# Gate logits of two of four tiles on GpSimd, with the gates at the start of their own chunk

### What does this kernel compute?

```python
xf = x.reshape(-1, D)                            # x is the layer norm of the residual, D = 128, E = 8
logits = xf @ gate_w.T + gate_b
ms = jnp.mean(logits * logits, axis=-1, keepdims=True)
logits = logits * jax.lax.rsqrt(ms + eps) * rms_w
gates = jax.nn.softmax(logits / TEMPERATURE, axis=-1)
g, idx = jax.lax.top_k(gates, TOP_K)             # TOP_K = 1
...
norm_g = masked / (masked + 1e-06)               # masked is g
h = jax.nn.gelu(jnp.einsum('nd,edh->neh', xf, w1) + b1, approximate=False)
y = jnp.einsum('neh,ehd->ned', h, w2) + b2
out = (y * norm_g[:, None, None]).sum(axis=1)
```

### What does the change do?

For chunks 1 to 15, the gate logits of tiles 0 and 1 are no longer made on TensorE. GpSimd multiplies the normalized tokens (broadcast over the 8 experts) by the gate weights (broadcast over the partitions by one transfer), 128 x 1,024 products for each tile, adds upper to lower halves twice (1,024, then 512 results), and VectorE sums the remaining 32 terms of each logit. `gate_in`, `gate_max` and GpSimd's `gates` move from the end of the chunk before to k = 0 and 1 of their own chunk. Chunk 0 keeps its logits and its order.

```diff
@@ -187,6 +187,10 @@
         b1_rows = sb("b1_rows", [HC, P], F32)
         b1_col = sb("b1_col", [P, HC], F32)
         gw = sb("gw", [E, D], F32)
+        gw_rows = Pr[0][:, 0:E * D].rearrange("p (e d) -> p e d", d=D)
+        ROWS = CT // 2
+        terms = Pr[1][:, 0:ROWS * E * D].rearrange("p (n d) -> p n d", d=D)
+        products = [Pr[1][:, E * D * k:E * D * k + E * D].rearrange("p (e d) -> p e d", d=D) for k in range(ROWS)]
         gw_parts = sb("gw_parts", [P, 2, E], F32R)
         gate_rows = sb("gate_rows", [1, 2, E], F32)
         b2_rows = sb("b2_rows", [E, D], F32)
@@ -200,6 +204,7 @@
         euler = sb("euler", [P, CT * E], F32)
         xn2 = xx[:, :, :].rearrange("p a (s d) -> p (a s) d", d=D)
         yT = On[:, 0:2, :].rearrange("p a q -> p (a q)")
+        lg_rows = sb("lg_rows", [P, CT // 2, E], F32)
         lg = sb("lg", [P, CT, E], F32)
         lg2 = sb("lg2", [P, CT, E], F32)
         ms = sb("ms", [P, CT], F32)
@@ -218,6 +223,8 @@
         sum_banks = [banks[1], banks[0]]
         last_banks = [bank_y, banks[1]]
 
+        rows_summed = sem("rows_summed")
+        gw_rows_in, products_done, lg_rows_done = sem("gw_rows_in"), sem("products_done"), sem("lg_rows_done")
         b1_in, gw_in, b2_in = sem("b1_in"), sem("gw_in"), sem("b2_in")
         small_ready, gwh_done, small_done, w_hi_done, w_lo_done = [sem(n_) for n_ in
             ("small_ready", "gwh_done", "small_done", "w_hi_done", "w_lo_done")]
@@ -330,7 +337,7 @@
                         stack_q(i + 2, *turn(r, u, 2))
                 batches(sp, step)
                 spread_sums(B - 1)
-
+                sp.dma_start(Pr[0][:, 0:E * D], gate_w.rearrange("e d -> (e d)").unsqueeze(0).to_broadcast([P, E * D])).then_inc(gw_rows_in, 16)
 
                 def chunk_step(c, r, u, more):
                     if not more:
@@ -464,10 +471,26 @@
                 gate_exp(0)
                 divide(B - 1)
 
+                def row_logits(c):
+                    pool.wait_ge(gw_rows_in, 16)
+                    pool.wait_ge(xn2_done, c + 1)
+                    if after(c, 2):
+                        pool.wait_ge(bias_added, c)
+                    for k in range(ROWS):
+                        pool.tensor_tensor(products[k], xn2[:, k, :].unsqueeze(1).to_broadcast([P, E, D]), gw_rows,
+                                           ALU.mult).then_inc(products_done, 1)
+                    pool.wait_ge(products_done, (ROWS + 1) * c - 1)
+                    pool.tensor_tensor(terms[:, :, 0:D // 2], terms[:, :, 0:D // 2], terms[:, :, D // 2:D], ALU.add).then_inc(products_done, 1)
+                    pool.wait_ge(products_done, (ROWS + 1) * c)
+                    pool.tensor_tensor(terms[:, :, 0:D // 4], terms[:, :, 0:D // 4], terms[:, :, D // 4:D // 2],
+                                       ALU.add).then_inc(lg_rows_done, 1)
+
                 def chunk_step(c, r, u, more):
+                    if after(c, 1):
+                        gates(c)
                     if more:
                         rsqrt_var(c + 1, 1 - u)
-                        gates(c + 1)
+                        row_logits(c + 1)
                 chunks(pool, chunk_step)
 
             @block.scalar
@@ -746,10 +769,18 @@
 
                     dve.wait_ge(lg_ready, c + 1)
                     parts = bank_x(c)[:, 0:CT * 2 * E].rearrange("p (j a e) -> p j a e", a=2, e=E)
-                    dve.tensor_tensor(lg2[:, :, :], parts[:, :, 0, :], gate_bc[:, 0:1, :].to_broadcast([P, CT, E]),
+                    first = ROWS if after(c, 1) else 0
+                    some = slice(first, CT)
+                    if first:
+                        dve.wait_ge(lg_rows_done, c)
+                        dve.tensor_reduce(lg_rows[:, :, :].rearrange("p j e -> p (j e)"), terms[:, :, 0:D // 4], axis=AX.X,
+                                          op=ALU.add).then_inc(rows_summed, 1)
+                        dve.wait_ge(rows_summed, c)
+                        dve.tensor_tensor(lg[:, 0:first, :], lg_rows[:, :, :], gate_bc[:, 0:1, :].to_broadcast([P, first, E]), ALU.add)
+                    dve.tensor_tensor(lg2[:, some, :], parts[:, some, 0, :], gate_bc[:, 0:1, :].to_broadcast([P, CT - first, E]),
                                       ALU.add).then_inc(bias_added, 1)
                     dve.wait_ge(bias_added, c + 1)
-                    dve.tensor_tensor(lg[:, :, :], lg2[:, :, :], parts[:, :, 1, :], ALU.add).then_inc(fv, 1)
+                    dve.tensor_tensor(lg[:, some, :], lg2[:, some, :], parts[:, some, 1, :], ALU.add).then_inc(fv, 1)
                     dve.wait_ge(fv, 6 * c + 2)
                     dve.tensor_tensor(lg2[:, :, :], lg[:, :, :], lg[:, :, :], ALU.mult).then_inc(fv, 1)
                     dve.wait_ge(fv, 6 * c + 3)
@@ -914,10 +945,10 @@
                             gate_out(c, u)
                         if more and k == 11:
                             low_x(c + 1, 1 - u)
-                        if more and k == 13:
-                            gate_in(c + 1)
-                        if more and k == 14:
-                            gate_max(c + 1)
+                        if k == 0 and after(c, 1):
+                            gate_in(c)
+                        if k == 1 and after(c, 1):
+                            gate_max(c)
                         low_hidden(c, k)
                 chunks(dve, chunk_step)
                 last_bias(0)
@@ -1085,7 +1116,7 @@
 
                 def logits(c, u):
                     pe.wait_ge(xlo_done, c + 1)
-                    for k in range(CT):
+                    for k in range(ROWS if after(c, 1) else 0, CT):
                         tok = slice(k * P, k * P + P)
 
                         at = k * 2 * E
```

### What did one profiled run look like?

How to read it: one execution, slowest core, us unless ns; L and a number is a source line. 1 busy time by engine, 2 the same in 40 slices (tenths; PEclk the granted TensorE clock), 3 DMA queues, 4 the chain that set the end, 5 groups by cost and what they waited for, 6 DMA issues and landing times.

```text
span 975.1 us, 26345 instructions
## 1 busy us (share of the span) xinstructions
PE 948.9 (97%) x8890; PEld 789.3 (81%) x8890; DVE 790.6 (81%) x3291; ACT 642.4 (66%) x996; POOL 533.8 (55%) x512
## 2 busy tenths in 40 slices
PE   7899999999999999999999999999999999999998
PEld 6778888888888888888888778888888888888886
DVE  4789999999999999999998856777777777777775
ACT  3155646565565646555564567888888888888886
POOL 2166877878687777768686755333333333333330
PEclk9699999999999999999999999999999999999999
DMA  5455555646465555646455410000000000000000
GB/s 141 99 145 130 147 144 138 161 120 176 119 159 132 132 150 124 154 122 145 114 131 128 106 30 16 12 12 11 11 11 11 11 11 11 11 11 11 11 12 22
DMA packets 80224, 81.43 MB, mean 84 GB/s; under 512 B 12180, under 2 KB 67508, under 8 KB 80116
## 3 DMA queue, kind: packets, MB, share of 16 engines
q1 hardware_dynamic: 71140, 63.23, 25.0%
q10 hardware_dynamic: 8976, 16.81, 7.3%
HBM read 7.64 MB, written 4.19 MB: 12 GB/s over the span
## 4 chain that ended last, share of the span: by engine, by line
PE 71%; DVE 18%; issue 5%; ACT 2%; DMA 1%; POOL 1%; SPq 1%; ACTq 0%; DVEq 0%; POOLq 0%
PE bank L1110 18%; PE scores_q L1103 14%; DVE scores_q L692 10%; PE bank L1039 5%; PE scores_k L1103 5%; PE bank L1050 4%; DVE qmax L692 4%; PE scores_q L1010 4%; PE scores_q L1013 3%; PE scores_k L1023 3%; PE bank L992 3%; DVE q_lo L676 3%; PE bank L1058 2%; ACT q_hi L522 2%; PE bank L976 1%
## 5 line engine op out<-in xcount | busy, mean ns | idle before, releaser
L692 DVE CUSTOM_DVE_ANT_0 scores_q<-scores_q,mask 128x128 f32<-128x128 f32 x1008 | 323.9, 392 | 19.1 <-PE scores_q L1010 17.5
L786 DVE TENSOR_TENSOR Qstack<-probs,Qstack 128x512 fp32r<-128x512 f32 x256 | 179.5, 702 | 104.3 <-ACT probs L574 102.1
L551 ACT ACTIVATE probs<-scores_k 128x1536 f32<-128x1536 f32 x126 | 183.1, 1453 | 59.2 <-PE scores_k L1025 57.3
L1110 PE MATMUL bank<-Qstack,w_hi 128*128 128x512 f32 x512 | 202.5, 396 | 1.4 <-DVE Qstack L786 1.3
L397 POOL TENSOR_SCALAR_AFFINE_SELECT probs<-probs 128x512 f32<-128x512 f32 x256 | 157.8, 643 | 43.5 <-ACT probs L551 42.3
L572 ACT ACTIVATE Qstack<-scores_q,b_col 128x512 fp32r<-128x512 f32 x192 | 132.5, 690 | 49.5 <-PE scores_q L1103 30.5
L692 DVE DVE_READ_ACCUMULATOR2_ANT qmax<- 128x1 f32 x1024 | 141.6, 138 | 0.7
L541 ACT ACTIVATE O<-bank 128x256 f32<-128x256 f32 x124 | 44.3, 383 | 144.8 <-PE bank L1039 90.0
L574 ACT ACTIVATE probs<-scores_q,b_col 128x512 f32<-128x512 f32 x192 | 130.8, 681 | 0.0
L406 POOL TENSOR_TENSOR probs<-probs 128x512 f32<-128x512 f32 x93 | 117.8, 1284 | 2.6
L1110 PEld LDWEIGHTS bank<-Qstack,w_hi 128*128 128x128 f32 x512 | 96.0, 188 | 26.4 <-ACT probs L574 2.1
(11 more groups left out here) (177 smaller groups left out, 1936.4 us busy)
## 6 DMA issues: line engine op xcount, KB each, us to landing
Qstack<-q_hi SPq DMA_DIRECT2D x248, 128.0 KB, 4.0
rdb<-rden SPq DMA_DIRECT2D x256, 64.0 KB, 2.0
Qstack<-q_lo ACTq DMA_DIRECT2D x120, 128.0 KB, 4.0
X<-in_L_attn_x_bld SPq DMA_DIRECT2D x16, 256.0 KB, 3.0
out<-probs SPq DMA_DIRECT2D x15, 256.0 KB, 2.3
w_raw<-in_L_ffn_w SPq DMA_DIRECT2D x8, 256.0 KB, 2.9
Qstack<-On SPq DMA_DIRECT2D x8, 128.0 KB, 2.4
probs<-in_L_attn_Wq SPq DMA_DIRECT2D x2, 256.0 KB, 4.0
```

The lines of the kernel that those rows point to most:

```text
L551: act.activation(Pr[(NG * u + t) % PR][:, 0:PG], bank[:, :, :].rearrange("p a q -> p (a q)"), ACT.Exp).then_inc(exp_done, 1)
L692: ins = dve.tensor_tensor_reduce(part, part, late, 1.0, MASKED, ALU.add, ALU.max, qmax[:, G * t + j, min(a_, 1):min(a_, 1) + 1])
L786: dve.tensor_tensor(h_lo[k % NH], hid[k % NH], h_hi[k % NH].bitcast(F32), ALU.subtract).then_inc(hlo_done, 1)
L1110: ins = pe.matmul(sum_banks[u][:, :], ws[:, k, :], hs[k % NH], start=(k == 0 and m == 0), stop=(k == HC - 1 and m == 2))
```

### How long did it take before?

| | before |
|---|---|
| time, median of 3 (lowest to highest) | 978.97 us (977.31 to 980.63) |
| the profiled execution: time, span | 976.78 us, 975.1 us |
| TensorE busy over the span | 97% |
| VectorE, ScalarE, GpSimd busy over the span | 81%, 66%, 55% |
| stretch 740 to 764 us: TensorE, VectorE, ScalarE, GpSimd busy | 24.00, 17.62, 20.71, 8.25 us of 24.00 |
| granted TensorE clock in that stretch | 1.00 of full speed |

### What was predicted before the run?

TensorE's stream was taken as the bound. Stalls of 4.4 to 7.6 us, plus 0.7 for the beginning, less 0.45 saved, middle 6 us for each of 15 chunks, add 90 us: 1069 us, range 1030 to 1105.

### Did it help?

New time over old: 1.1197, so slower.

The change takes the kernel from 978.19 us to 1095.06 us (medians, four runs each, 1094.72 to 1097.42 after); the ratio is 1.1197, 95% interval 1.1169 to 1.1226. That is 117 us, or 7.8 us for each of the 15 chunks that have the new work. Of the runs further down, two of the kernel cut into small pieces (1064.35 and 1064.81 us, granted clock 0.951) were in a slower state than its other two (1040.24 and 1041.3 us, 0.971 and 0.973), and only those two are compared.

The account below looks back on a forecast made before the run.

Parts of the forecast that it names:

- TensorE runs without a gap: From about 620 us on, TensorE's products alone bound a 24.18 us chunk; half the gate products leaving saves 0.45 us each.
- A subtraction hardly moves: VectorE's subtraction L786 inside a GpSimd tensor_tensor took 2.03 us instead of 0.69, ending 0.55 us after GpSimd.
- The block: GpSimd's four new instructions per chunk, 8.3 us or 10.7 us long, hold VectorE off; loss 7.6 or 4.4 us.
- the low end: One L786 slips in between GpSimd's four instructions: 10.7 us pass, holding 5.6 us of work; about 4.4 us lost per chunk.
- The crowded beginning of a chunk: Before unit 0, gate_in needs about 1.9 us and gate_max awaits GpSimd's 1.01 us root: 0.4 to 0.9 us over slack.
- gave a subtraction 0.7 us before TensorE waits for it: Slack at unit 0: L786 ended at 754.62, its product began at 755.32, 0.7 us later.
- The sum: Per chunk: 4.4 to 7.6, plus 0.7, less 0.45 us, giving 4.6 to 7.8; middle 6, times 15, is 90 us.
- the forecast's rival case: VectorE not held up and the beginning absorbed: only 6.8 us gained in all, 972 us; faster was given 0.04.

### Why was the prediction right, and where a term of it was missing?

The main cause is that GpSimd's streaming tensor_tensor instructions shut out VectorE instructions that feed TensorE. With the four GpSimd instructions, and the transfer of the weights they read, added to the old kernel and nothing else changed, it took 1102.0 us (one run); with the change as made, but powers that read almost nothing in place of them, 995.6 us against 980.45 us before. The change itself took 1095.06 us.

- *TensorE runs without a gap, so what leaves its stream is gained and what makes it wait is lost.* Right. Half of the eight logit products of a chunk, 0.90 us, is 0.45 us or 6.8 us in all; 60 matmuls are gone (8,890 to 8,830). In the chunk read after the change TensorE waits four times, each time for VectorE's subtraction.
- *A subtraction hardly moves while a GpSimd tensor_tensor streams.* Right, and it was read from a stretched row of the profile before, 2.03 us for 0.69 (a second one, of 2.17 us, stands at 590.59). After the change a subtraction that began inside a product took 2.33 us. The Trainium skill, page "SBUF — State Buffer", section "Who interferes with whom", says that a VectorE instruction with two SBUF inputs contends with a GpSimd instruction that reads SBUF, by an exclusive lock. By that rule the loser waits for the end of the instruction; the trace agrees: with the same products and sums cut into pieces of 256 elements, VectorE's waits shrank to 0.1 to 0.5 us and the kernel took 1041 us, and the subtraction of 2.33 us ended 0.55 us behind the end of the product in which it began.
- *The block costs 4.4 us a chunk if one subtraction slips in between GpSimd's instructions, 7.6 us if none does.* The two stalls in the middle of the chunk read were 0.73 + 3.80 = 4.53 us, the low end. VectorE does get in between, but what gets in isn't only subtractions: two of the turns went to gate steps of 4 elements, 1.92 and 2.16 us instead of 0.17 and 0.16. From the first product's start to the second sum's end (820.00 to 829.68) three subtractions got their turn, where the low end counted four, and the first product began while an earlier subtraction was still running. So it is in part luck that the low end fits so closely.
- *What was missing: the clock.* The sum priced all work at TensorE's full rate. After the long stalls of two chunks the granted clock was 0.59 and 0.54 for 4.18 and 6.91 us, which cost 1.6 and 3.0 us, on average 2.3 us. With powers in place of the products there was no long stall and the clock stayed at 1.00.
- *The crowded beginning of a chunk, where the gate steps now stand, costs 0.4 to 0.9 us.* Too small: the two late starts at k = 0 and 1 were 0.52 + 0.90 = 1.42 us. GpSimd's root was counted at 1.01 us and took 1.44, because a subtraction had begun just before it. The forecast also gave a subtraction 0.7 us before TensorE waits for it, which was read too large: a product that waits starts 0.14 us behind the subtraction's end (808.15 behind 808.01), so 0.56 us of it can be used. The move alone, with all logits on TensorE, cost 12 us in all (992.54 us, ratio 1.0118).
- *The sum.* Forecast: 4.6 to 7.8 us a chunk, middle 6, so 1069 us, range 1030 to 1105. Read: 4.53 + 1.42 + 2.3 for the clock + 0.24 for three restarts at full clock (the second product behind each wait starts 0.31 us after the first instead of 0.23) - 0.45 = 8.04 us, and the mean of 14 chunks is 32.2 - 24.2 = 8.0 us. The measured time lies in the range, 26 us above the middle. The mechanism of the stalls was right; the size was off by the clock, which had no term, and by the beginning. That the sum stayed in the range is in part luck, since the stalls came out at their low end and left room for the clock.

In the forecast's rival case VectorE isn't held up and the crowded beginning is absorbed, and the time was to be 972 us. With powers in place of the products the first condition holds and the second doesn't: the kernel took 995.6 us and a chunk 25.3 us instead of 24.2, as the two late starts at k = 0 and 1 outweigh the 0.45 us saved.

### What carries over to other kernels?

Before moving elementwise work to an idle GpSimd, look which VectorE instructions will run beside it, and whether they hand something to the bounding engine within their slack: here 9.7 us of GpSimd work a chunk (679.7 less 533.8 us, over 15 chunks) that was free by its own busy time cost 4.5 us of stalls and about 2.3 us of lower clock, for 0.45 us saved. A stretched row of an otherwise constant group (2.03 us among 0.69) was enough to see it ahead. When a stall of a busy TensorE is priced, price also the stretch behind it, at the clock that rows show after such stalls.

### What did the runs show of the hardware?

- One-input VectorE instructions differ: beside the streaming products a tensor_scalar of 128 x 4 elements waited (1.92 us for 0.17), while a tensor_reduce and reciprocals of like size did not (0.17 and 0.18 us). The Trainium skill, page "SBUF — State Buffer", section "Who interferes with whom", says that tensor_scalar can, under conditions on its operands, enter two-port modes and contend; this trace agrees in that it waited.
- The exclusion works both ways: GpSimd's root of 4 elements took 1.44 us where a subtraction had just begun, 1.01 us where none was running, and its products of 1,024 elements took 2.73 and 2.82 us where a subtraction was running at their start, against 2.34 us for a sum of as many results.
- GpSimd's powers don't hold VectorE off for as long as they run. Within the power of 32 elements, 5.81 us from 809.86, a subtraction took its usual 0.69 us, and so did one beside the powers of 12 elements. The same section of "SBUF — State Buffer" in the Trainium skill says that the winner keeps the ports for the whole instruction; for these powers the measurement differs from that, and it decides.
- Behind a wait of 3.6 us TensorE's granted clock was 0.52 to 0.59, close to its lower level, for 4.18 to 9.37 us; behind waits of 0.36 to 0.74 us it was 1.00. With the four GpSimd instructions added to the old kernel, waits of the same length as after the change were followed by longer stretches at the lower clock, and why is open.
